# Fused adaLN block: the FFN bias row of the last batch moved from TensorE to GpSimd

## The edit

The extra matmul of `ffn`, the row `brow`, and the steps `bias_high` (ScalarE) and `bias_low` (VectorE) that split it are gone. GpSimd does `add_bias` for the last batch too, after each tile's `dequant`, and `final` waits for it in every batch. The hand-written order of the last stage is another on ScalarE, GpSimd and VectorE; TensorE's is the same.

```diff
-        brow = w_hi[:, K_, 0, :]
...
-                last = product(f_bank(b, t)[:, :],
-                               [p for kb in range(KB) for p in split3(xd_hi[:, t % 2, kb, :], xd_lo[:, t % 2, kb, :],
-                                                                      wd_hi[:, kb, :], wd_lo[:, kb, :])],
-                               stop=not last_batch(b))
-                if last_batch(b):
-                    if t == 0:
-                        pe.wait_ge(blo_ok, 1)
-                    last = pe.matmul(f_bank(b, t)[:, :], sel[:, :], brow, start=False, stop=True)
-                last.then_inc(f_done, 1)
+                product(f_bank(b, t)[:, :],
+                        [p for kb in range(KB) for p in split3(xd_hi[:, t % 2, kb, :], xd_lo[:, t % 2, kb, :],
+                                                               wd_hi[:, kb, :], wd_lo[:, kb, :])]).then_inc(f_done, 1)
...
-            def bias_high():
-                act.wait_ge(rows_ld[GBB], 16 * NB)
-                act.wait_ge(k_mm, KB * NCH)
-                nc.scalar.activation(brow, rows[:, GBB, :], ACT.Identity).then_inc(bhi_ok, 1)
...
-            def bias_low():
-                dve.wait_ge(bhi_ok, 1)
-                nc.vector.tensor_tensor(brow[64:P], rows[64:P, GBB, :], brow[64:P].bitcast(f32), ALU.subtract).then_inc(blo_ok, 1)
...
                 dve.wait_ge(f_done, TT * b + t + 1)
-                if not last_batch(b):
-                    dve.wait_ge(x2b_ok, TT * b + t + 1)
+                dve.wait_ge(x2b_ok, TT * b + t + 1)
```

The end of GpSimd's list:

```diff
             dequant(14, 2)
-            dequant(14, 3)
+            add_bias(14, 2)
             scale_row(15, 0)
             rstd_b(15, 0)
+            dequant(14, 3)
             scale_row(15, 1)
             rstd_b(15, 1)
+            add_bias(14, 3)
             scale_row(15, 2)
             rstd_b(15, 2)
             dequant(15, 0)
+            add_bias(15, 0)
+            dequant(15, 1)
             scale_row(15, 3)
             rstd_b(15, 3)
-            dequant(15, 1)
+            add_bias(15, 1)
             dequant(15, 2)
+            add_bias(15, 2)
             dequant(15, 3)
+            add_bias(15, 3)
```

A piece of ScalarE's list:

```diff
+            exp_q(13, 3)
+            xd_high(11, 2)
+            delta_high(13, 2)
             centre(12, 2)
             squares(12, 2)
-            xd_high(11, 2)
-            exp_q(13, 3)
-            delta_high(13, 2)
             xd_high(11, 3)
+            delta_high(13, 3)
             centre(12, 3)
-            delta_high(13, 3)
-            bias_high()
+            squares(12, 3)
             xd_high(12, 0)
-            squares(12, 3)
```

More of the change, by code:

```diff
@@ L163, in adaln_block @@
             sem, ("q_mm", "qe_ok", "q_ok", "x_ok", "ln_ok", "dhi_ok", "tn_ok", "dlo_ok"))
-        wphi_ok, wplo_ok, c_mm, c_ok, chi_ok, clo_ok, oc_ok, bhi_ok, blo_ok = map(
-            sem, ("wphi_ok", "wplo_ok", "c_mm", "c_ok", "chi_ok", "clo_ok", "oc_ok", "bhi_ok", "blo_ok"))
+        wphi_ok, wplo_ok, c_mm, c_ok, chi_ok, clo_ok, oc_ok = map(
+            sem, ("wphi_ok", "wplo_ok", "c_mm", "c_ok", "chi_ok", "clo_ok", "oc_ok"))
         qn = [sem(f"qn{i}") for i in range(2)]
@@ L1124, in _ @@
             delta_high(12, 1)
+            exp_q(12, 3)
             xd_high(10, 3)
-            exp_q(12, 3)
             delta_high(12, 2)
             centre(11, 3)
+            delta_high(12, 3)
             squares(11, 3)
-            delta_high(12, 3)
             const_high()
@@ L1136, in _ @@
             squares(12, 0)
-            centre(12, 1)
-            squares(12, 1)
             nc.scalar.preload_act_table_set(LN_EXP_SET)
@@ L1142, in _ @@
             gelu(12, 2)
+            centre(12, 1)
+            squares(12, 1)
             nc.scalar.preload_act_table_set(LN_EXP_SET)
             exp_q(13, 1)
+            xd_high(11, 0)
             delta_high(13, 0)
-            xd_high(11, 0)
-            delta_high(13, 1)
             nc.scalar.preload_act_table_set(GELU_SET)
@@ L1152, in _ @@
             exp_q(13, 2)
+            delta_high(13, 1)
+            exp_q(13, 3)
+            xd_high(11, 2)
+            delta_high(13, 2)
             centre(12, 2)
             squares(12, 2)
-            xd_high(11, 2)
-            exp_q(13, 3)
-            delta_high(13, 2)
             xd_high(11, 3)
+            delta_high(13, 3)
             centre(12, 3)
-            delta_high(13, 3)
-            bias_high()
+            squares(12, 3)
             xd_high(12, 0)
-            squares(12, 3)
             nc.scalar.preload_act_table_set(GELU_SET)
@@ L1167, in _ @@
             centre(13, 0)
-            squares(13, 0)
             nc.scalar.preload_act_table_set(LN_EXP_SET)
             exp_q(14, 0)
+            squares(13, 0)
             nc.scalar.preload_act_table_set(GELU_SET)
             gelu(13, 2)
-            centre(13, 1)
-            squares(13, 1)
             nc.scalar.preload_act_table_set(LN_EXP_SET)
@@ L1183, in _ @@
             delta_high(14, 1)
-            centre(13, 2)
+            centre(13, 1)
             exp_q(14, 3)
@@ L1187, in _ @@
             delta_high(14, 2)
-            squares(13, 2)
+            squares(13, 1)
             xd_high(12, 3)
             delta_high(14, 3)
+            centre(13, 2)
+            squares(13, 2)
+            xd_high(13, 0)
             centre(13, 3)
             squares(13, 3)
-            xd_high(13, 0)
             nc.scalar.preload_act_table_set(GELU_SET)
@@ L1214, in _ @@
             centre(14, 2)
+            xd_high(13, 2)
             exp_q(15, 3)
-            xd_high(13, 2)
             delta_high(15, 2)
+            xd_high(13, 3)
             squares(14, 2)
-            xd_high(13, 3)
             delta_high(15, 3)
             centre(14, 3)
+            xd_high(14, 0)
             squares(14, 3)
-            xd_high(14, 0)
             nc.scalar.preload_act_table_set(GELU_SET)
@@ L1228, in _ @@
             squares(15, 0)
+            gelu(15, 2)
             centre(15, 1)
             squares(15, 1)
-            gelu(15, 2)
             gelu(15, 3)
@@ L1236, in _ @@
             xd_high(14, 2)
+            xd_high(14, 3)
+            xd_high(15, 0)
             centre(15, 3)
             squares(15, 3)
-            xd_high(14, 3)
-            xd_high(15, 0)
             xd_high(15, 1)
@@ L1353, in _ @@
             add_bias(10, 0)
+            dequant(10, 1)
             scale_row(10, 2)
-            dequant(10, 1)
             rstd_b(10, 2)
@@ L1374, in _ @@
             scale_row(11, 3)
+            dequant(11, 0)
             rstd_b(11, 3)
-            dequant(11, 0)
             add_bias(11, 0)
+            dequant(11, 1)
+            add_bias(11, 1)
             scale_row(12, 0)
-            dequant(11, 1)
+            dequant(11, 2)
             rstd_b(12, 0)
-            add_bias(11, 1)
-            dequant(11, 2)
             add_bias(11, 2)
@@ L1388, in _ @@
             dequant(12, 0)
+            add_bias(12, 0)
             scale_row(12, 2)
@@ L1393, in _ @@
             dequant(12, 1)
+            add_bias(12, 1)
+            dequant(12, 2)
+            add_bias(12, 2)
+            dequant(12, 3)
             scale_row(13, 0)
-            dequant(12, 2)
+            add_bias(12, 3)
             rstd_b(13, 0)
-            dequant(12, 3)
+            dequant(13, 0)
+            add_bias(13, 0)
             scale_row(13, 1)
             rstd_b(13, 1)
-            dequant(13, 0)
-            dequant(13, 1)
             scale_row(13, 2)
@@ L1405, in _ @@
             rstd_b(13, 3)
-            dequant(13, 2)
-            dequant(13, 3)
+            dequant(13, 1)
+            add_bias(13, 1)
             scale_row(14, 0)
             rstd_b(14, 0)
+            dequant(13, 2)
             scale_row(14, 1)
+            add_bias(13, 2)
+            dequant(13, 3)
+            rstd_b(14, 1)
+            add_bias(13, 3)
             dequant(14, 0)
-            rstd_b(14, 1)
+            add_bias(14, 0)
             dequant(14, 1)
+            add_bias(14, 1)
             scale_row(14, 2)
@@ L1970, in _ @@
             k_of(15, 1)
+            newton_a(11, 0)
+            v_of(15, 1)
+            newton_b(11, 0)
             q_scale(10, 2)
-            v_of(15, 1)
-            newton_a(11, 0)
+            q_adaln(10, 3)
             q_recip(10, 2)
-            newton_b(11, 0)
+            q_amax(10, 3)
+            q_of(11, 1)
             q_grid(10, 2)
-            q_adaln(10, 3)
-            q_of(11, 1)
-            q_amax(10, 3)
             minus_x(11, 1)
@@ L2012, in _ @@
             q_adaln(11, 0)
+            q_adaln(11, 1)
             q_of(12, 0)
@@ L2015, in _ @@
             minus_x(12, 0)
-            q_amax(11, 0)
             q_of(12, 1)
@@ L2019, in _ @@
             minus_x(12, 1)
+            q_amax(11, 0)
             q_of(12, 2)
@@ L2026, in _ @@
             newton_b(12, 0)
-            xd_low(10, 3)
             newton_a(12, 1)
             q_recip(11, 0)
+            q_of(12, 3)
+            xd_low(10, 3)
+            minus_x(12, 3)
```

(167 more changed lines are left out.)

## The computation

```python
h = _layernorm(x) * (1 + ca) + sa
x = x + ga * attn(h)      # linear attention, then gelu
h = _layernorm(x) * (1 + cb) + sb
x = x + gb * ffn(h)
# attn: Q, K = elu(h @ W + b) + 1;  KV = sum(K * V);  Ksum = sum(K)
#       gelu((Q * KV / (Q * Ksum + 1e-6)) @ Wo + bo)
# ffn:  xd = mx_quantize(h), wd = mx_quantize(weight), blocks of 32
#       xd @ wd.T + bias
```

## Where the time went without the edit

| | us |
|---|---|
| median of three runs | 1004.44 (1004.2 to 1006.62) |
| the profiled execution, its own time | 1004.85 |
| span of its profile | 1003.0 |
| TensorE busy (span) | 983.6 (98%) |
| VectorE busy | 806.4 (80%) |
| ScalarE busy | 620.8 (62%) |
| GpSimd busy | 389.1 (39%) |

### One profiled run, no edit

How to read it: one execution, slowest core, us unless ns; L and a number is a source line. 1 busy time by engine, 2 the same in 40 slices (tenths; PEclk the granted TensorE clock), 3 DMA queues, 4 the chain that set the end, 5 groups by cost and what they waited for, 6 DMA issues and landing times.

```text
span 1003.0 us, 13538 instructions
## 1 busy us (share of the span) xinstructions
PE 983.6 (98%) x4524; PEld 793.3 (79%) x4524; DVE 806.4 (80%) x1593; ACT 620.8 (62%) x1046; POOL 389.1 (39%) x344
## 2 busy tenths in 40 slices
PE   6999999999999999999999999999999999999998
PEld 2567888888888888888888888888888787787877
DVE  5668759887969879796987879788787968898886
ACT  3324567656657566565756567475665867978961
POOL 0000332543607154370715436072543733542342
PEclk9999999999999999999999999999999999999999
DMA  8737564614334352363535134363414133274112
GB/s 303 295 126 272 212 232 151 241 35 143 136 116 168 116 177 77 135 231 116 169 116 171 39 140 166 137 252 116 162 39 172 60 117 127 82 252 147 53 54 84
DMA packets 47781, 148.79 MB, mean 148 GB/s; under 512 B 4680, under 2 KB 4680, under 8 KB 37984
## 3 DMA queue, kind: packets, MB, share of 16 engines
q1 hardware_dynamic: 47712, 147.93, 41.3%
HBM read 91.25 MB, written 56.66 MB: 147 GB/s over the span
## 4 chain that ended last, share of the span: by engine, by line
PE 84%; ACT 7%; DVE 4%; issue 3%; DMA 1%; POOL 1%; SPq 0%; ACTq 0%; DVEq 0%; POOLq 0%
PE kvq_ps L411 46%; PE o_ps L411 25%; PE ta_ps L411 3%; PE ta_ps L429 3%; PE tx_ps L515 2%; PE o_ps L548 2%; ACT xr L848 1%; ACT xr L851 1%; DMA wof<-wmod 1%; DMA xa<-x 1%; DVE hu_lo L1527 1%; ACT junk L924 1%; ACT lt L866 0%; ACT ta_ps L900 0%; DVE xr L1519 0%
## 5 line engine op out<-in xcount | busy, mean ns | idle before, releaser
L411 PE MATMUL kvq_ps<-hu_hi,w_hi 128*128 128x512 f32 x512 | 202.5, 395 | 0.3 <-DVE ek L1479 0.3
L411 PE MATMUL kvq_ps<-hu_lo,w_hi 128*128 128x512 f32 x512 | 199.8, 390 | 0.0
L411 PE MATMUL kvq_ps<-hu_hi,w_lo 128*128 128x512 f32 x512 | 199.4, 390 | 0.0
L1259 POOL TENSOR_TENSOR g<-g,rows 128x512 f32<-128x512 f32 x44 | 61.3, 1402 | 244.4 <-ACT g L900 244.4
L411 PEld LDWEIGHTS kvq_ps<-hu_lo,w_hi 128*128 128x128 f32 x512 | 96.1, 188 | 20.4
L411 PEld LDWEIGHTS kvq_ps<-hu_hi,w_hi 128*128 128x128 f32 x512 | 96.2, 188 | 20.0 <-DVE ek L1479 0.7
L411 PEld LDWEIGHTS kvq_ps<-hu_hi,w_lo 128*128 128x128 f32 x512 | 96.2, 188 | 19.1
L848 ACT ACTIVATE xr<-kvq_ps,b_all 128x512 f32<-128x512 f32 x64 | 44.0, 687 | 104.4 <-PE kvq_ps L411 104.3
L1270 POOL TENSOR_TENSOR h<-h,rows 128x512 f32<-128x512 f32 x56 | 76.8, 1371 | 75.9 <-ACT h L913 75.9
L411 PE MATMUL kvq_ps<-hq_hi,w_hi 128*128 128x512 f32 x256 | 101.1, 395 | 1.2 <-DVE xr L1502 0.9
L411 PE MATMUL kvq_ps<-hq_lo,w_hi 128*128 128x512 f32 x256 | 99.9, 390 | 0.0
(11 more groups left out here) (252 smaller groups left out, 2265.8 us busy)
## 6 DMA issues: line engine op xcount, KB each, us to landing
xa<-x SPq DMA_DIRECT2D x16, 1024.0 KB, 6.9
h_spill<-hu_hi SPq DMA_DIRECT2D x16, 1024.0 KB, 8.9
h_spill<-hu_lo SPq DMA_DIRECT2D x16, 1024.0 KB, 11.0
hq_hi<-h_spill SPq DMA_DIRECT2D x16, 1024.0 KB, 4.9
hq_lo<-h_spill SPq DMA_DIRECT2D x16, 1024.0 KB, 7.0
misc<-x SPq DMA_DIRECT2D x64, 256.0 KB, 2.7
out<-g SPq DMA_DIRECT2D x48, 256.0 KB, 2.0
rows<-mod_rows SPq DMA_DIRECT2D x16, 256.0 KB, 4.6
```

The source lines that it names most:

```text
L411: last = pe.matmul(psum, a, b, start=start and m == 0, stop=stop and m == len(parts) - 1)
L1259: nc.gpsimd.tensor_tensor(gt(b)[:, t, :], gt(b)[:, t, :], rows[:, GA, :], ALU.mult).then_inc(gg_ok, 1)
```

## On the chip

The kernel needs nearly the same time, 0.13% more.

The changed kernel takes 1006.37 us (median of 20 runs, 1005.51 to 1007.14) against 1004.97 us before (median of 20 runs). The ratio is 1.0013, with a 95% interval of 1.0007 to 1.0019. The profiled execution took 1006.53 us, with a span of 1004.7 us.

What follows compares the result with a forecast made beforehand. TensorE was taken to bound the last stage: 2.8 us saved on the path plus some 0.3 us, with collisions roughly offset by uncounted products and better order, gave likeliest 1001.3 us, range 999.0 to 1004.6.

Steps and rivals of the forecast that it cites:

- What the removal gives: TensorE, last stage: each bias matmul gone saves 0.23 us; ten after 954 us (2.3 us) and two around 917 to 923 (0.5).
- What the new order gives: Last stage: the better order, with the four uncounted products, gives back roughly what the collisions on VectorE eat; no separate size.
- the four uncounted matmuls: Bias products beside stretches where the chain runs through ScalarE; they count only if the new order feeds TensorE earlier.
- What the additions cost: Sixteen GpSimd additions, 20.6 us, off the path themselves; about ten collisions of 1 us each stretch VectorE's SBUF-only operations.
- the queue: Follow-up theory, old order: GpSimd's next steps standing behind the addition cost; with small replacements the time stays near 1009 us.
- The late row: Follow-up theory: the first addition's 8.33 us wait for its row costs; loading it earlier saves 2 us, to about 1004.3.
- The strongest way to the other side: Ahead of 954 us: additions delay dequantization, stretch two or three more VectorE and ScalarE links by 1 to 1.8 us each.

## Review

### Why the prediction was wrong

The forecast was 1001.3 us (999.0 to 1004.6), faster; measured are 1006.37 us, slower by 0.13%.

**What the removal gives: right.** The prediction counted 0.23 us for each bias matmul, and twelve of the sixteen on the chain, 2.8 us. With the matmul and the splitting of its row taken out and nothing put in, in the old order, the kernel took 1001.68 us against 1004.51: 2.8 us (2.0 to 4.3, so the count of twelve isn't shown).

**What the new order gives: the step that failed.** The prediction took the redone lists for something that gives back, together with the four uncounted matmuls, roughly what the additions cost. No row stood behind that gain. The new lists with no bias added anywhere in the last batch took 1005.15 us: they cost 3.5 us, more than the removal brings, and feed TensorE later and not earlier. **This is the main cause of the measured outcome.** In the traces 2.45 us of it are lost before chunk 12's attention, some 34 us before the first new addition starts. As the traces read, ScalarE's `exp_q(12, 3)` was put ahead of a copy out of a PSUM bank that TensorE waits for, so that its next product is held up by 1.5 us, and VectorE's quantization ahead of a sum on the chain; these two edits were not tried one by one. With only that early part of the lists put back and all else as changed, the kernel took 1004.26 us, 2.1 us less (1.8 us if each is set against the kernel before in its own runs). Another 1.0 us goes near the end, where a transpose now waits for a dequantization of GpSimd; that was seen in the traces of the new lists with and without additions, and was not tried by itself.

**What the additions cost: mis-sized, the mechanism right.** The prediction expected some ten collisions on VectorE of 1 us each, and that they would eat no more than four uncounted matmuls and the better order give back. Put into the old order with nothing else redone, the additions made 1009.93 us, 8.25 us more than without. In the trace 5.1 us of this fall at one place, where TensorE waits 4.37 us in place of 1.46 and then runs at a granted clock of 0.59 for some us; the lower clock, worth 2.2 us here, was in no term of the sum. In the new lists the additions cost 1.2 us (1006.37 against 1005.15). So the new lists do shelter them, at a price of 3.5 us of their own: -2.8, +3.5 and +1.2 us come to 1.9 us. The 1006.37 us were measured beside 1004.97 us for the kernel before and the others beside 1004.51; with each set against its own, the last term is 0.8 us and the sum the measured 1.4 us.

**That it is mostly the collisions and not the queue: shown for the old order.** In the old order, with each addition replaced by two GpSimd operations on one column, for nearly the same time and at the same place, the kernel took 1002.79 us in place of 1009.93; with no bias at all it took 1001.68. VectorE's operation on the two SBUF tiles `xr` and `hu_hi` took 1.76 us beside an addition and 0.69 us beside a small operation. The Trainium skill, "SBUF — State Buffer", section "Who interferes with whom", says that a VectorE instruction with two SBUF inputs contends with a GpSimd instruction that reads SBUF, and that one with at most one SBUF input, outside the 2-port modes, does not. The changed kernel's trace agrees with both: 1.78 us for `hu_lo` from two SBUF tiles at 883.35, 0.69 us for `xd_lo` from a PSUM bank and one SBUF tile at 986.08, while GpSimd worked from 985.89 to 986.94 us. The small operations read SBUF as well, and beside them VectorE's operation on two SBUF tiles kept its 0.69 us: there the measurement shows no such cost for VectorE.

**The late row: a rival that fell.** The first addition waited 8.33 us for its row. With the row loaded earlier the wait went and the time stayed, 1006.50 us. In both traces the third product of chunk 13's attention waits for another step of VectorE and starts within 0.1 us of the same time; what holds that step was not tried.

**The strongest way to the other side** was given 1006 us, by additions that stretch two or three links ahead of 954 us. The time came out so, but in part by luck: the larger part of the loss, the order by itself, wasn't in it.

### What to carry to other kernels

A change of order is a term of the sum like any other: read, for each step that is moved, what now stands in front of it and which bank or buffer the bottleneck waits for behind it. Before giving a hand-set order away for a new operation, time the removal alone, the order alone and the operation alone; here they were -2.8, +3.5 and about +1 us, and no total would have told. Work moved to GpSimd is, as here, to be priced by what it does to VectorE's operations on two SBUF operands and so to TensorE's longest wait, not by whether GpSimd is idle.

### What was not expected of the hardware

GpSimd operations on a 128x1 column took from 0.54 us to 1.0 us, the longer ones beside VectorE, but two VectorE operations of 128x512 kept their 0.69 us beside one, so here the harm went by what an operation moves and not by how long the engine is taken.

TensorE's clock makes two traces harder to compare. Before the change the granted clock was 0.71 between 846 and 850 us, so part of that stretch ran at the lower of the two levels (1.2 and 2.4 GHz), after TensorE had stood still for 1.98 us; twelve matmuls took 4.56 us there, against 2.72 elsewhere. In the changed kernel's trace it stayed at 1.00 in the same place, after an idle time of 3.14 us. This gave the changed kernel back 1.6 of its 3.2 us at chunk 12's attention, and it lost them again: with the new lists and no additions the clock did fall (4.53 us from the first product's start to the second's, 3.10 in the changed kernel), and still the third product of chunk 13's attention starts at 897.68 us there and at 897.54 in the changed kernel. The changed kernel itself shows both: of its 20 runs 7 had a mean granted clock of 1.0, as in its trace (median 1005.99 us), and 13 one of 0.998, as in the traces where the clock fell (1006.49 us). So the change doesn't decide it, and a fall seems to be worth about 0.5 us at the end; what decides it stays open.
